# Two-layer decoder: combination weights as a ratio, sequences in pairs, and two chosen experts fetched per sequence

## The diff under test

In combine, a token's second probability is divided by its first once at the stage's start. VectorE marks the second slot with that ratio and then, in one operation, marks the first slot with 1 and adds; the first probability is applied when the product is added to the residual, per sequence instead of per four. GpSimd marks nothing there. Two sequences are turned, copied from PSUM and multiplied together.

In the last stage, SyncE reads the two chosen experts' numbers of each sequence and issues two transfers inside SBUF, which put the two experts' weights (196.6 KB each) into one of four buffers. GpSimd scales these two and adds them. It also spreads the keys, after ScalarE has copied them out of PSUM with their bias; VectorE's operation on the keys and ScalarE's share of the mixing are gone. The gate hands on two shares per sequence instead of four. Stores of finished sequences are issued between the fetches.

```diff
-        weighted = st.sb("weighted", [C, 2, 4, 3 * C]) if mixed else None
+        weighted = st.sb("weighted", [C, 2, 2, 3 * C]) if mixed else None
+        selected = st.sb("selected", [C, SEL, 2, 3 * C]) if mixed else None
+        chosen = [st.sem(f"chosen{k}") for k in range(SEL)]
...
+        early = []
+
+        def store(sp, n):
+            sp.wait_ge(x_done, GB * (n + 1))
+            sp.dma_start(core.out.rearrange("(n g) t c -> n t g c", g=GB)[n], core.x[:, n * GB:(n + 1) * GB, :]).then_inc(stored, 16)
...
+                if mixed:
+                    for b in range(B):
+                        if b >= SEL:
+                            sp.wait_ge(mix_first, b - SEL + 1)
+                        for k in range(2):
+                            expert = sp.value_load(mixed[3][b:b + 1, k:k + 1], min_val=0, max_val=3)
+                            sp.dma_start(selected[:, b % SEL, k, :], mixed[2][:, bass.ds(expert, 1), :]).then_inc(chosen[b % SEL], 16)
+                        if last and b >= 12 and (b - 12) % GB == 0:
+                            early.append((b - 12) // GB)
+                            store(sp, early[-1])
                 if last:
-                    out = core.out.rearrange("(n g) t c -> n t g c", g=GB)
                     for n in range(NG):
-                        sp.wait_ge(x_done, GB * (n + 1))
-                        sp.dma_start(out[n], core.x[:, n * GB:(n + 1) * GB, :]).then_inc(stored, 16)
+                        if n not in early:
+                            store(sp, n)
...
                 def mix(b):
 
-                    gate, _, experts = mixed
+                    pool.wait_ge(chosen[b % SEL], 32 * (b // SEL + 1))
+                    shares = mixed[0][:, 2 * b:2 * b + 2].rearrange("p (e a) -> p e a", a=1).broadcast_to([C, 2, 3 * C])
+                    nc.gpsimd.tensor_tensor(weighted[:, b % 2, :, :], selected[:, b % SEL, :, :], shares, ALU.mult).then_inc(mix_first, 1)
+                    pool.wait_ge(mix_first, b + 1)
                     if b >= 2:
                         pool.wait_ge(projected, b - 1)
-                    w = weighted[:, b % 2, :, :]
-                    shares = gate[:, 4 * b + 1:4 * b + 4].rearrange("p (e a) -> p e a", a=1).broadcast_to([C, 3, 3 * C])
-                    nc.gpsimd.tensor_tensor(w[:, 1:4, :], experts[:, 1:4, :], shares, ALU.mult).then_inc(mix_step, 1)
-                    pool.wait_ge(mix_first, b + 1)
-                    pool.wait_ge(mix_step, 3 * b + 1)
-                    nc.gpsimd.tensor_tensor(w[:, 0:2, :], w[:, 0:2, :], w[:, 2:4, :], ALU.add).then_inc(mix_step, 1)
-                    pool.wait_ge(mix_step, 3 * b + 2)
-                    nc.gpsimd.tensor_tensor(wmix[:, b % 2, :], w[:, 0, :], w[:, 1, :], ALU.add).then_inc(mix_step, 1)
+                    nc.gpsimd.tensor_tensor(wmix[:, b % 2, :], weighted[:, b % 2, 0, :], weighted[:, b % 2, 1, :], ALU.add).then_inc(mix_step, 1)
...
-                if spread_on_pool:
-                    spread_keys(0)
+                spread_keys(0)
                 for t in range(B + (5 if closing else 0)):
                     if clip:
                         subtract_maximum(t, 0)
-                    if spread_on_pool and t + 1 < B:
+                    if t + 1 < B:
...
-                def mix_one(b):
-
-                    if b >= 2:
-                        act.wait_ge(mix_step, 3 * b - 3)
-                    nc.scalar.activation(weighted[:, b % 2, 0, :], mixed[2][:, 0, :], ACT.Identity, scale=mixed[0][:, 4 * b:4 * b + 1]).then_inc(mix_first, 1)
-
                 def copy_qk(b):
                     act.wait_ge(projected, b + 1)
-                    if spread_on_pool:
-                        k_bias = bk[:, :] if biased else 0.0
-                        nc.scalar.activation(kT[:, b % 2, :], core.psum[:, MISC_BANK, K_AT], ACT.Identity, bias=k_bias).then_inc(k_copied, 1)
-                    else:
-                        act.wait_ge(k_copied, b + 1)
+                    if b >= 2:
+                        act.wait_ge(k_done, b - 1)
+                    k_bias = bk[:, :] if biased else (mixed[1][:, 1, b:b + 1] if mixed else 0.0)
+                    nc.scalar.activation(kT[:, b % 2, :], core.psum[:, MISC_BANK, K_AT], ACT.Identity, bias=k_bias).then_inc(k_copied, 1)
                     q_bias = bq[:, :] if biased else (mixed[1][:, 0, b:b + 1] if mixed else 0.0)
                     nc.scalar.activation(qT[:, b % 2, :], core.psum[:, MISC_BANK, Q_AT], ACT.Identity, bias=q_bias).then_inc(q_done, 1)
...
-                    if mixed and t + 3 < B:
-                        mix_one(t + 3)
...
-                def bias_and_spread_keys(b):
-
-                    dve.wait_ge(projected, b + 1)
-                    k_in = core.psum[:, MISC_BANK, K_AT].rearrange("p (a n) -> p a n", a=1).broadcast_to([C, QUAD, nk])
-                    mask = place[:, :].rearrange("p (h a) -> p h a", a=1).broadcast_to([C, QUAD, nk])
-                    nc.vector.scalar_tensor_tensor(out=keys_q[:, b % 2, :, :], in0=k_in, scalar=mixed[1][:, 1, b:b + 1], in1=mask,
-                                                   op0=ALU.add, op1=ALU.mult).then_inc(k_copied, 1)
...
-        c1 = st.sb("c1", [T, 4, SLOTS])
+        inv = st.sb("inv", [T, B])
+        ratio = st.sb("ratio", [T, B])
         c2 = st.sb("c2", [T, 4, SLOTS])
         cw = st.sb("cw", [T, 4, SLOTS])
-        both = st.sb("both", [128, 4, 4, 128])
+        both = st.sb("both", [128, 3, 2, 4, 128])
...
             def _(pool):
                 st.clear_retired(pool)
-
-                def mark_first(b):
-
-                    if b >= 4:
-                        pool.wait_ge(cw_ready, b - 3)
-                    nc.gpsimd.tensor_scalar(c1[:, b % 4, :], iota256[:, :], slot_read[:, b, 0:1], prob[:, b, 0:1], ALU.is_equal,
-                                            ALU.mult).then_inc(first_marked, 1)
-
-                def rsqrt(n):
+                for n in range(NG):
                     pool.wait_ge(ve_done, n + 1)
-                    nc.gpsimd.tensor_tensor(rstd[:, n % 2, :], ve[:, n % 2, :], core.pow_half[:, :], ALU.pow).then_inc(rstd_done, 1)
-
-                for t in range(STEPS):
-                    if t < B and t % 3 != 2:
-                        mark_first(t)
-                    n = group_at(t, 8)
-                    if n is not None:
-                        rsqrt(n)
...
+                def turn(p):
+                    if p >= 2:
+                        pe.wait_ge(both_done, p - 1)
+                    for k in range(2):
+                        for s in range(2):
+                            nc.tensor.transpose(core.psum[:, pair_bank(p) + k, (2 + s) * 128:(3 + s) * 128],
+                                                given[:, 2 * p + k, 8 * s:8 * s + 8, :].rearrange("p e s -> p (e s)"), core.ident[:, :])
+                    for k in range(2):
+                        b = 2 * p + k
+                        pe.wait_ge(cw_ready, b + 1)
+                        for s in range(2):
+                            mm = nc.tensor.transpose(core.psum[:, pair_bank(p) + k, s * 128:(s + 1) * 128], cw[:, b % 4, s * 128:(s + 1) * 128],
+                                                     core.ident[:, :])
                     mm.then_inc(turned, 1)
...
-                def copy_both(b):
-                    act.wait_ge(turned, b + 1)
-                    if b >= 4:
-                        act.wait_ge(y_ready, b - 3)
-                    nc.scalar.activation(both[:, b % 4, :, :], core.psum[:, TURN_BANK + b % 2, :].rearrange("p (s t) -> p s t", s=4),
+                def copy_both(p):
+                    act.wait_ge(turned, p + 1)
+                    if p >= 3:
+                        act.wait_ge(y_ready, p - 2)
+                    nc.scalar.activation(both[:, p % 3, :, :, :], core.psum[:, pair_bank(p):pair_bank(p) + 2, :].rearrange("p k (s t) -> p k s t", s=4),
                                          ACT.Identity).then_inc(both_done, 1)
...
                 def mark_second(b):
-                    if b % 3 == 2:
-                        nc.vector.tensor_scalar(c1[:, b % 4, :], iota256[:, :], slot_read[:, b, 0:1], prob[:, b, 0:1], ALU.is_equal,
-                                                ALU.mult).then_inc(first_here, 1)
-                    nc.vector.tensor_scalar(c2[:, b % 4, :], iota256[:, :], slot_read[:, b, 1:2], prob[:, b, 1:2], ALU.is_equal,
-                                            ALU.mult).then_inc(second_marked, 1)
-
-                def weights(b):
-                    if b % 3 == 2:
-                        dve.wait_ge(first_here, b // 3 + 1)
-                    else:
-                        dve.wait_ge(first_marked, b - b // 3 + 1)
-                    dve.wait_ge(second_marked, b + 1)
+                    nc.vector.tensor_scalar(c2[:, b % 4, :], iota256[:, :], slot_read[:, b, 1:2], ratio[:, b:b + 1], ALU.is_equal,
+                                            ALU.mult).then_inc(marked, 1)
+
```

(145 more changed lines are left out.)

15 lines of the change are left out of this document (5 added, 10 removed).

## The computation

```python
def _collect(eo_b, ei_b, pos_b, tk_b):          # block 3
    out = eo_b[ei_b, pos_b]
    return jnp.sum(tk_b[..., None] * out, axis=1)
...
pooled = hidden_states.mean(axis=1)             # block 6
logits = jax.nn.relu(pooled @ Wg1 + bg1) @ Wg2 + bg2
vals, idx = jax.lax.top_k(logits, 2)
sm = jax.nn.softmax(vals, axis=-1)
weights = jnp.zeros_like(logits).at[jnp.arange(B)[:, None], idx].set(sm)
def moe_proj(W, b):
    Wc = jnp.einsum('be,ecd->bcd', weights, W)
    bc = weights @ b
    return jnp.einsum('btc,bcd->btd', hidden_states, Wc) + bc[:, None, :]
# q, k, v = moe_proj(...); 16-head attention over 128 tokens, out @ Wo + bo
```

## Baseline

| | before |
|---|---|
| time, median of 3 runs | 1284.59 us |
| the profiled execution's own time | 1285.14 us |
| its span | 1283.3 us |
| PE busy | 1113.5 us (87%) |
| DVE busy | 973.5 us (76%) |
| ACT busy | 868.3 us (68%) |
| POOL busy | 544.5 us (42%) |
| granted TensorE clock, mean | 0.948 |

### Profiler output for the unedited kernel

The page is one execution under the profiler, slowest core; times in us unless marked ns, Lnnn a source line. Parts: engine busy times, 40 slices in busy tenths (PEclk is TensorE's granted clock), DMA queues, the critical chain, the costliest instruction groups (busy, mean ns, idle before and its releaser), DMA issues. The chain is left out here.

```text
span 1283.3 us, 27632 instructions
## 1 busy us (share of the span) xinstructions
PE 1113.5 (87%) x10294; PEld 878.1 (68%) x10295; DVE 973.5 (76%) x2377; ACT 868.3 (68%) x1652; POOL 544.5 (42%) x601
## 2 busy tenths in 40 slices
PE   6649999986976799999879999999999848888885
PEld 3327777785355477777668888988888725666664
DVE  5936777758667599999837777777777748999996
ACT  5627888853446588888737666666666528888885
POOL 3956766620056133333310101111111176999993
PEclk9968999987989699999989999999999959999999
DMA  4000000020000200000010000000000000000000
GB/s 111 1 7 2 2 2 2 2 53 1 1 1 1 58 2 2 2 2 2 2 32 1 1 2 1 2 1 2 1 1 2 1 2 2 9 10 9 18 10 18
DMA packets 23255, 12.20 MB, mean 10 GB/s; under 512 B 8906, under 2 KB 22806, under 8 KB 23126
## 3 DMA queue, kind: packets, MB, share of 16 engines
q1 hardware_dynamic: 22550, 10.44, 3.3%
q10 hardware_dynamic: 576, 0.00, 0.0%
HBM read 8.34 MB, written 2.10 MB: 8 GB/s over the span
## 5 line engine op out<-in xcount | busy, mean ns | idle before, releaser
L1616 POOL TENSOR_TENSOR xattn_rstd<-xattn_ve,pow_half 128x1 f32<-128x1 f32 x32 | 17.6, 549 | 331.4 <-DVE xattn_ve L1855 331.4
L1818 DVE TENSOR_REDUCE xattn_negmax<-psum 128x4 f32<-128x308 f32 x128 | 61.3, 479 | 92.8 <-PE psum L1691 92.8
L1759 ACT ACTIVATE xattn_uv<-psum 128x616 f32<-128x616 f32 x124 | 84.7, 683 | 41.4 <-PE psum L1668 41.4
L1764 ACT ACTIVATE xattn_sc<-xattn_sc 128x308 f32<-128x308 f32 x128 | 58.9, 460 | 64.3 <-DVE xattn_sc L1825 60.7
L905 POOL TENSOR_TENSOR xattn_sc<-xattn_sc,xattn_negmax 128x616 f32<-128x616 f32 x64 | 77.7, 1214 | 52.1 <-DVE xattn_negmax L1189 52.1
L1668 PE MATMUL psum<-ctxT,xattn_at 96*128 96x154 f32 x512 | 89.5, 297 | 1.5 <-DVE xattn_bt L1871 1.4
L1128 ACT ACTIVATE attn_pT<-psum 128x1024 f32<-128x1024 f32 x64 | 65.3, 1020 | 34.4 <-PE psum L1006 34.4
L1194 DVE TENSOR_REDUCE attn_negmax<-psum 128x8 f32<-128x1024 f32 x64 | 77.8, 1216 | 14.1 <-PE psum L988 14.1
L1691 PE MATMUL psum<-xattn_uv,xT 128*128 128x308 f32 x256 | 87.6, 423 | 0.9 <-DVE xattn_uv L1874 0.9
L1668 PE MATMUL psum<-ctxT,xattn_bt 96*128 96x154 f32 x512 | 87.9, 294 | 0.0
L1194 DVE TENSOR_REDUCE ffn_negmax<-psum 128x8 f32<-128x1024 f32 x64 | 78.1, 1220 | 8.0 <-PE psum L988 8.0
(11 more groups left out here) (322 smaller groups left out, 3339.9 us busy)
## 6 DMA issues: line engine op xcount, KB each, us to landing
x<-in_x_dram SPq DMA_DIRECT2D x8, 256.0 KB, 4.9
out_dram<-x SPq DMA_DIRECT2D x8, 256.0 KB, 2.8
front_cin<-in_ctx_dram SPq DMA_DIRECT2D x4, 231.0 KB
w_gate<-in_L_ffn_w_gate_dram SPq DMA_DIRECT2D x1, 512.0 KB, 4.4
w_up<-in_L_ffn_w_fc_dram SPq DMA_DIRECT2D x1, 512.0 KB, 6.7
w_down<-in_L_ffn_w_proj_dram SPq DMA_DIRECT2D x2, 256.0 KB, 6.1
xattn_wq<-in_L_xattn_Wq_dram SPq DMA_DIRECT2D x1, 512.0 KB, 4.8
xattn_wo<-in_L_xattn_Wo_dram SPq DMA_DIRECT2D x1, 512.0 KB, 8.0
```

Of the source, the lines that this page charges most:

```text
L1616: nc.gpsimd.tensor_tensor(rstd[:, b % 2:b % 2 + 1], ve[:, b % 2:b % 2 + 1], core.pow_half[:, 0:1], ALU.pow).then_inc(rstd_done, 1)
L1759: nc.scalar.activation(uv[:, n % 2, :, :, 2 * nk * j:2 * nk * (j + 1)], core.psum[:, bank:bank + 2, 0:WIDE].rearrange("p u (b k) -> p u b ...
L1764: nc.scalar.activation(probabilities(u), probabilities(u), ACT.Exp, scale=scale).then_inc(p_ready, 1)
L1818: nc.vector.tensor_reduce(negmax[:, u % 2, :], scores(u), X_AXIS, ALU.max, negate=True).then_inc(max_step, 1)
```

## A guess before measuring

VectorE was taken to bound both changed stages. Last stage's pace -13 us, its longer start +5 us and combine -5 us summed to -13 us, from 1284.6 to 1272 us, range 1263 to 1281.

## Measured

Change in run time: -1.6%.

The changed kernel takes 1263.53 us (median of 4 runs, 1261.91 to 1267.16) against 1284.64 us before (4 runs). The ratio is 0.9839, with a 95% interval of 0.9822 to 0.9855: 21.1 us less. The profiled execution took 1262.89 us, its span is 1260.8 us.

What follows compares the result with a forecast made beforehand.

Steps and rivals of the forecast that it cites:

- all three terms of the sum: Last stage's faster pace, -13 us; its longer start, +5 us; combine without VectorE's wait for GpSimd's marks, -5 us.
- the one for a loss: Last stage: a longer start before the first scores, charged at 5 us.
- the two for gains: Last stage: 13 us won by a faster pace; combine: 5 us won.
- The main cause: Last stage: VectorE works almost without a gap; the spreading of the keys, 743 ns of 6.87 us a sequence, leaves it.
- The condition: Last stage, GpSimd: mixing falls from 2107 ns to about 1.4 us, spreading costs about 0.9 us; less to do in all.
- The size of the pace: Last stage: 6.45 us a sequence, near attn's 6.46, instead of 6.87; 0.42 us x 31 = 13 us won.
- My other worry: Last stage: keys queue behind GpSimd's norm and mixing, and scores wait for them; hence not the full 743 ns won.
- The start: Last stage: expert-number reads, a transfer (4.9 us for 256 KB), three mixings and the first spreading precede first scores; 5 us charged.
- Later fetches: Last stage: fetches after the start run four sequences ahead and stay hidden.
- The way to the slower side: Last stage: SyncE's reads and transfers at 7.5 us a sequence would lose 20 us, time near 1300 us; slower: 0.08.
- Combine: Combine stage: VectorE's 8.9 us wait for GpSimd's marks goes; residual addition in pieces and dearer fused operation give back; 5 us won.

## Looking back

### Why the prediction was right, and where its sizes were off

I had forecast 1272 us, between 1263 and 1281; 1263.53 us was measured, at the fast edge. The way and the main mechanism were right; all three terms of the sum were too small, and the one for a loss covered part of what the two for gains missed.

**The main cause.** VectorE set the pace of the last stage, and taking the spreading of the keys off it made the stage's loop 17.6 us shorter (217.83 to 200.26 us from first to last maximum). With the keys put back on VectorE and everything else changed, the loop took 217.80 us and the kernel 1278.04 us. I said so, and that was right. GpSimd does the same spreading in 1041 ns where VectorE took 743 ns: the move paid because of where the wait was, not because the work got cheaper. The Trainium skill, in "GPSIMD Engine Reference", section "Engine selection", puts elementwise work on VectorE, GpSimd being about twice as slow with two inputs. The two durations agree in direction, with 1.4 times here (VectorE's operation also added the bias). The loop shows that the move can pay all the same where VectorE bounds the stage.

**The condition.** I said that GpSimd could take the keys because its mixing got lighter. Right: with four experts mixed as before and the keys on GpSimd, the loop took 243.34 us and the kernel 1308.58 us, slower than before the change. From the norm to the end of the keys GpSimd then needed 7.6 us, more than the 6.2 us that VectorE's work on a sequence lasts.

**The size of the pace.** I put 6.45 us a sequence by taking the attn stage, at 6.46 us, as the model; that gave 13 us. Measured were 6.33 us. The model was the step that was mis-sized: attn has one VectorE operation more per sequence (174 ns), which I named and did not subtract. My other worry, that the keys queue behind GpSimd's norm and mixing, is real but small: the waiting chain runs VectorE, GpSimd, TensorE and back over two sequences, 12.66 us, so a delay in it is shared by two, and sequences alternate between 6.22 and 6.43 us.

**The start.** I charged 5 us for a longer start: reads of the expert numbers and a transfer ahead of the first mixing, for which I had the 4.9 us of a 256 KB load from DRAM, and three mixings ahead of the first keys on GpSimd. It was 6.7 us longer. From the first read to the landing of the second transfer 5.0 us passed, so the 4.9 us came out, but by luck: the second transfer itself landed 2.2 us after its issue, and the two reads and first issue ahead of it, which I had not priced, took 2.7 us. What I left out was SyncE's wait: it reads the first expert number only when the output weights have landed, 1.8 us after it issued their load. And the first keys lay for 2.7 us behind the second and third mixing, about as much as the lighter first mixing saved. With the first fetch issued ahead of that wait and the first keys spread ahead of the second and third mixing, the start got 4.25 us shorter and the kernel took 1260.38 us. The Trainium skill, in "DMA: Bandwidth & Descriptors", section "Anatomy of one DMA", fits a transfer on GpSimd's path as about 2.0 us fixed plus bytes over 436 GB/s, which would be an estimated 2.45 us for 192 KB; SyncE's transfers here took 2.1 us (median), near it on another path, and no run varies their size.

**Later fetches.** Hidden, as I said: the only wait for one is the first. The way to the slower side that I named, SyncE needing over 7 us for a sequence, did not come: its reads and issues take 2.4 us a sequence.

**Combine.** I took 5 us: VectorE's wait of 8.9 us for GpSimd's marks, less what a residual addition in four pieces and the dearer fused operation would give back. It gave 10.8. The wait did go. The give-back was mis-sized: VectorE's marks, sums and residual addition took 37.4 us before and 37.2 us with the ratio alone, because the marks of the first slot that it no longer makes pay for the dearer operations. With the ratio alone, one sequence at a time, combine gained 5.1 us, near my 5, but by luck: what ate the rest was a wait that I had not named, 6.0 us for TensorE's product at the residual addition, where it had been 1.9. With pairs, to which I had given nothing, and the orders and buffers written with them, that wait is 1.2 us, and the other 5.7 us come. The step that failed is that I looked at the one wait in VectorE's rows and not at which engine it would wait for next.

The terms measured are -17.6, +6.7 and -10.8, with -0.8 in stretches where little or nothing changed: 22.5 us between the spans of the two profiled executions (21.1 us between the medians of all runs), where I had summed to 13.

### What to carry to other kernels

An operation may move to an engine that does it slower, if it leaves the engine that sets the pace and the other one has room; make the room first, and add up the receiving engine's whole queue for one round, not its busy share. When a wait is taken away, look for the next one on the same engine: combine's ratio alone lost 4 us to one. A new transfer that hides well in the loop still shows at the start of its stage, so put its first issue and the first consumer's work ahead of everything that can wait.

### What the runs showed of the hardware that was not expected

A 192 KB copy inside SBUF, with its source chosen by a number read from SBUF, landed 2.1 us after its issue, against 4.7 us for 256 KB from DRAM in the same run; the read of the number took SyncE 277 ns and the issue 494 ns (medians), and with the register instructions between them SyncE issued one such fetch every 1.19 us.

GpSimd's power of -0.5 on 128x4 values took 1.39 us while VectorE was marking both slots, 1.18 us where only its last two fused marks, of the first slot, ran beside it, and 1.01 us at combine's end, when VectorE had nothing to do:

```profile
394.42 1.39 POOL L1375 TENSOR_TENSOR combine_rstd<-combine_ve,pow_half 128x4 f32<-128x4 f32 x1 [3.87 <-DVE combine_ve L1487]
399.67 1.18 POOL L1375 TENSOR_TENSOR combine_rstd<-combine_ve,pow_half 128x4 f32<-128x4 f32 x1 [3.87 <-DVE combine_ve L1487]
...
407.29 1.01 POOL L1375 TENSOR_TENSOR combine_rstd<-combine_ve,pow_half 128x4 f32<-128x4 f32 x1 [2.72 <-DVE combine_ve L1487]
```

The Trainium skill, in "GPSIMD Engine Reference", section "Specifications", says that GpSimd shares its SBUF interfaces with VectorE and meets contention when VectorE's instruction has two inputs in SBUF; the fused mark is one of these. The 1.18 us fit that. But the marks of the second slot read one tile, and beside them it took longer still; with the ratio alone it took 1.10 us beside marks of both kinds. No run here isolates the cause.
